# The first convolution's bias folded into W1_r and a shift of the normalised own rows

### What does this kernel compute?

```python
def _sage_conv(x, src, tgt, W_l, b, W_r):
    agg = _mean_aggregate(x, src, tgt, x.shape[0])
    return agg @ W_l + b + x @ W_r
...
h = jax.nn.relu(_sage_conv(x, src, tgt, W1_l, b1, W1_r))   # x is layernorm(input rows)
return _sage_conv(h, src, tgt, W2_l, b2, W2_r)
```

### What does the change do?

The bias b1 no longer enters as a product. For rows whose columns are shifted by one, (xn + 1) @ W = xn @ W + s, where s is the row of W's column sums. So with fold = b1 - s and W' = W1_r + fold / 256 in every row, (xn + 1) @ W' = xn @ W1_r + b1 up to terms that vanish: the columns of W' sum to b1, and a normalised row sums to zero. In the set-up, TensorE sums W1_r's columns with a ones tile, and VectorE forms fold and W'. In each group of stage A VectorE adds 1 to the shift of the own rows (own_shift), which ScalarE uses in the same normalisation as before. The four bias products of each group's output are gone. W1_r moves to the last place of the four weights, the bias tables have two rows in place of three, and some semaphores are merged.

```diff
-        convs = ("w1l", "w1r", "w2l", "w2r")
+        convs = ("w1l", "w2l", "w2r", "w1r")
...
+            gp.dma_start(b1_row[:, :], b1.rearrange("(a d) -> a d", a=1).broadcast_to([P, D])).then_inc(q["bias_ld"], 16)
-            for n, t in enumerate((b1, b2, fb2)):
+            for n, t in enumerate((b2, fb2)):
...
+            dve.wait_ge(q["w1r"], 1)
+            after(v.tensor_tensor(fold[:, :], b1_row[:, :], banks[3][:, 0:D], ALU.subtract), st)
+            w1r_stage = weights[convs.index("w1r")][2]
+            for k in range(KD):
+                part_k = w1r_stage[:, k * D:(k + 1) * D]
+                last = v.scalar_tensor_tensor(part_k, fold[:, :], 1.0 / D, part_k, ALU.mult, ALU.add)
+            last.then_inc(q["w1r"], 1)
...
                 dve.wait_ge(a["nmr"], g + 1)
+                v.tensor_scalar(own_shift[:, s, :], NMR[0:R, s, 0:TN], 1.0, None, ALU.add)
                 v.tensor_tensor(NMR[:, s, TN:], NMR[:, s, TN:], number, ALU.mult).then_inc(a["nme"], 1)
...
-                    last = s_.activation(XN[0:R, s, k, :], X[0:R, s, k, :], ACT.Identity, bias=NMR[0:R, s, k:k + 1],
+                    last = s_.activation(XN[0:R, s, k, :], X[0:R, s, k, :], ACT.Identity, bias=own_shift[:, s, k:k + 1],
                                          scale=RR[0:R, s, k:k + 1])
...
+            pe.wait_ge(q["w_ld"], 16 * len(convs))
+            w1r_stage = weights[convs.index("w1r")][2]
+            for k in range(KD):
+                last = t.matmul(banks[3][:, 0:D], ones[:, :], w1r_stage[:, k * D:(k + 1) * D], start=(k == 0), stop=(k == KD - 1))
+            last.then_inc(q["w1r"], 1)
...
             def dense(s, bias, wl, wr_, done):
                 for k in range(TN):
                     o = banks[4 + 2 * s + k // 2][0:R, (k % 2) * D:(k % 2) * D + D]
-                    t.matmul(o, ones_r[:, 0:R], bias_r[:, bias, :], start=True, stop=False)
+                    if bias is not None:
+                        t.matmul(o, ones_r[:, 0:R], bias_r[:, bias, :], start=True, stop=False)
                     for d in range(KD):
                         at = slice(R * k, R * k + R)
-                        three(o, XTH[:, s, d, at], XTL[:, s, d, at], w_hi[wr_][:, d, :], w_lo[wr_][:, d, :], False)
+                        three(o, XTH[:, s, d, at], XTL[:, s, d, at], w_hi[wr_][:, d, :], w_lo[wr_][:, d, :], False,
+                              bias is None and d == 0)
...
-                dense(s, 0, "w1l", "w1r", a["D"])
+                dense(s, None, "w1l", "w1r", a["D"])
...
-                dense(s, 1, "w2l", "w2r", b["D"])
+                dense(s, 0, "w2l", "w2r", b["D"])
```

More of the change, by code:

```diff
@@ L78, in gnn_ffn_kernel @@
         f2_hi, f2_lo = sb("f2_hi", [P, KH, D], f32r), sb("f2_lo", [P, KH, D], f32r)
[L79 to L82, removed]
+        bias_in = sb("bias_in", [2, 2, D])
+        bias_h = sb("bias_h", [2, 2, D])
+        bias_hi = sb("bias_hi", [2, 2, D], f32r)
+        bias_r = sb("bias_r", [P, 2, D], f32r)
+        b1_row, fold = sb("b1_row", [P, D]), sb("fold", [P, D])
         fb1_col = sb("fb1_col", [P, KH])
@@ L98, in gnn_ffn_kernel @@
         RT, RR, RP, NMR = (sb(n, [P, 2, TN + TE]) for n in ("RT", "RR", "RP", "NMR"))
+        own_shift = sb("own_shift", [R, 2, TN])
         wdot = sb("wdot", [R, 2, TN])
@@ L151, in gnn_ffn_kernel @@
         banks = [ctx.enter_context(nc.psum_tensor(f"ps_{i}", [P, 512], fp32)) for i in range(8)]
-        q = sems("q_", "dst_in src_in near_in pool_step pool_const bias_ld w_ld w_hi w_lo ends dram_out ends_in carries "
-                       "rest_set rest_out fix_ok fix_ga place listed carry_ld blk_last_ok blk_all blk_idx row_in lo_done lo_in rec_done rec_out dve_step near_set waited")
+        q = sems("q_", "w1r dst_in src_in near_in pool_const bias_ld w_ld w_hi w_lo ends dram_out ends_in carries "
+                       "rest_out fix_ok fix_ga place listed carry_ld blk_last_ok blk_all blk_idx row_in lo_in tables rec_out dve_step cleared waited")
         a = sems("a_", "x0 x1 rec0 rec1 rec2 rec3 st0 st1 ga0 ga1 idx stats aggr sqrt rstd nmr nme xn gn S T A D hi lo h")
@@ L187, in gnn_ffn_kernel @@
         weights = [(w, KD, stage[:, n * KD * D:(n + 1) * KD * D], w_hi[c], w_lo[c])
-                   for n, (c, w) in enumerate(zip(convs, (W1_l, W1_r, W2_l, W2_r)))]
+                   for n, (c, w) in enumerate(zip(convs, (W1_l, W2_l, W2_r, W1_r)))]
         weights += [(F1, KD, stage[:, :], f1_hi, f1_lo), (F2, KH, stage[:, :], f2_hi, f2_lo)]
@@ L195, in _ @@
             sp.dma_start(src_i, src_blk).then_inc(q["src_in"], 16)
-            sp.wait_ge(q["near_set"], 1)
+            sp.wait_ge(q["cleared"], 2)
             sp.dma_start(near_i[1:R, 0:1], dst_blk[0:R - 1, EB - 1:EB]).then_inc(q["near_in"], 16)
@@ L208, in _ @@
             sp.dma_start(carry_in[:, :], carry_dram.rearrange("c p -> p c")).then_inc(q["carry_ld"], 16)
-            sp.wait_ge(q["rec_done"], 1)
+            sp.wait_ge(q["tables"], 1)
             sp.dma_start(rec[0:E, :].rearrange("(p j) w -> p j w", p=R), stat[:, :, :]).then_inc(q["rec_out"], 16)
             sp.dma_start(rec[E:E + EC, :], pad_rec[:, :]).then_inc(q["rec_out"], 16)
-            sp.wait_ge(q["rest_set"], 1)
+            sp.wait_ge(q["cleared"], 1)
             sp.dma_start(rest_dram.rearrange("(p a) w -> p (a w)", p=R),
                          no_row[:, 0:2 * (REST_OCTS + 1) * OCT]).then_inc(q["rest_out"], 16)
-            sp.wait_ge(q["lo_done"], 1)
+            sp.wait_ge(q["tables"], 2)
             sp.dma_start(lo_dram.rearrange("(p k) -> p k", k=TN), lo_i[:, :]).then_inc(q["dram_out"], 16)
@@ L353, in _ @@
             gp.memset(ident[:, :], 0.0)
-            gp.memset(tri[:, :], 1.0).then_inc(q["pool_step"], 1)
-            pool.wait_ge(q["pool_step"], 1)
+            gp.memset(tri[:, :], 1.0).then_inc(q["pool_const"], 1)
+            pool.wait_ge(q["pool_const"], 1)
             gp.affine_select(out=ident[:, :], in_=ident[:, :], compare_op=ALU.not_equal, fill=1.0, base=0,
@@ L532, in _ @@
                 v.memset(wg[k].bitcast(i32), N)
-            after(v.memset(no_row, N), q["rest_set"])
-            after(v.memset(near_i[:, :], -1), q["near_set"])
+            after(v.memset(no_row, N), q["cleared"])
+            after(v.memset(near_i[:, :], -1), q["cleared"])
             v.memset(pad_rec[:, 1:2], -FAR)
@@ L557, in _ @@
             after(v.tensor_copy(run_end[:, 2:3], to_end[:, 0:1]), q["ends"])
-            dve.wait_ge(q["pool_const"], 1)
+            dve.wait_ge(q["pool_const"], 2)
             dve.wait_ge(q["blk_all"], 1)
@@ L576, in _ @@
             v.tensor_copy(ones_r[:, :], ones[:, :])
-            v.tensor_scalar(bias_r[:, :, :].rearrange("p n d -> p (n d)"), iota_n[:, 0:1].broadcast_to([P, 3 * D]), 0.0, None, ALU.mult)
+            v.tensor_scalar(bias_r[:, :, :].rearrange("p n d -> p (n d)"), iota_n[:, 0:1].broadcast_to([P, 2 * D]), 0.0, None, ALU.mult)
             after(v.tensor_copy(bias_hi[:, :, :], bias_in[:, :, :]), st)
@@ L594, in _ @@
             dve.wait_ge(q["src_in"], 16)
-            after(v.tensor_copy(stat[:, :, 0].bitcast(i32), src_i), q["rec_done"])
+            after(v.tensor_copy(stat[:, :, 0].bitcast(i32), src_i), q["tables"])
             dve.wait_ge(q["row_in"], 16 * TN)
@@ L602, in _ @@
             after(v.scalar_tensor_tensor(lo_f[:, :], blk_f[:, :], float(EB), blk_cnt[:, :], ALU.mult, ALU.add), st)
-            after(v.tensor_copy(lo_i[:, :], lo_f[:, :]), q["lo_done"])
+            after(v.tensor_copy(lo_i[:, :], lo_f[:, :]), q["tables"])
             weight_low(len(convs))
@@ L723, in repair @@
             def repair(f, second):
-                CHUNK_STEPS, ROW_STEPS = (4 if second else 7), (21 if second else 13)
+                CHUNK_STEPS, ROW_STEPS = (4 if second else 7), (21 if second else 14)
                 dve.wait_ge(q["fix_ok"], 1)
@@ L777, in repair @@
                                                        ALU.subtract, ALU.mult)
-                            last.then_inc(f["row_in"], 1)
+                            step_(last)
+                            all_rows = XN[0:R, 0].rearrange("p k d -> p (k d)")
+                            v.tensor_scalar(all_rows, all_rows, 1.0, None, ALU.add).then_inc(f["row_in"], 1)
                         else:
@@ L1126, in _ @@
                     act.wait_ge(q["w_ld"], 16 * len(convs))
+                    if n == convs.index("w1r"):
+                        act.wait_ge(q["w1r"], 2)
                 s_.activation(hi[:, :, :].rearrange(flat), at, ACT.Copy).then_inc(q["w_hi"], 1)
@@ L1245, in _ @@
             pe.wait_ge(q["blk_last_ok"], 1)
-            pe.wait_ge(q["pool_const"], 1)
+            pe.wait_ge(q["pool_const"], 2)
             t.matmul(banks[0][0:R, 0:R], ones[0:1, 0:R], blk_last[:, :], start=True, stop=True).then_inc(q["blk_all"], 1)
+            pe.wait_ge(q["w_ld"], 16 * len(convs))
[3 more added lines that the diff above has]
+            last.then_inc(q["w1r"], 1)
             pe.wait_ge(q["place"], 1)
```

(8 more changed lines are left out.)

### What did one profiled run look like?

The page is one execution under the profiler, slowest core; times in us unless marked ns, Lnnn a source line. Parts: engine busy times, 40 slices in busy tenths (PEclk is TensorE's granted clock), DMA queues, the critical chain, the costliest instruction groups (busy, mean ns, idle before and its releaser), DMA issues.

```text
span 3399.3 us, 79121 instructions
## 1 busy us (share of the span) xinstructions
PE 3120.1 (92%) x24170; PEld 3007.2 (88%) x24171; DVE 2451.0 (72%) x7768; ACT 1722.5 (51%) x3532; POOL 2068.1 (61%) x2361
## 2 busy tenths in 40 slices
PE   0999999999989999999999916799999999999998
PEld 0999999999989999999999915688888888888887
DVE  5788878888757999999999975455656555565654
ACT  2888888888865666666666601122222222222222
POOL 3556556556536666565665407776766767676776
PEclk9999999999999999999999957899999999999999
DMA  4666666666658888888888801211121111111111
GB/s 105 169 179 181 188 183 184 180 186 180 186 147 209 238 238 234 234 240 239 238 235 234 217 23 19 33 40 46 38 48 38 45 41 43 43 40 47 37 40 22
DMA packets 471191, 447.33 MB, mean 132 GB/s; under 512 B 171805, under 2 KB 426277, under 8 KB 471153
## 3 DMA queue, kind: packets, MB, share of 16 engines
q1 hardware_dynamic: 342721, 259.26, 27.2%
q0 software_dynamic: 126032, 184.50, 22.2%
q10 hardware_dynamic: 2400, 3.15, 0.3%
HBM read 317.76 MB, written 130.78 MB: 132 GB/s over the span
## 4 chain that ended last, share of the span: by engine, by line
PE 62%; POOL 12%; issue 12%; DMA 8%; DVE 5%; POOLq 0%; ACT 0%; DVEq 0%; SPq 0%; ACTq 0%
PE ps L1271 13%; PE ps L1259 13%; PE ps L1258 13%; PE ps L1257 13%; PE ps L1264 7%; POOL sb_X L382 6%; DMA sb_X<-result,sb_ig 6%; POOL sb_SG L382 4%; PE ps L1278 3%; DVE sb_XN L1001 2%; POOL rest_rows L468 1%; DVE sb_G L1025 1%; DVE sb_G L923 1%; POOL sb_pool_scrap L348 0%; PE ps L1376 0%
## 5 line engine op out<-in xcount | busy, mean ns | idle before, releaser
L382 POOL DMA_INDIRECT sb_GB<-hidden,sb_idx x500 | 517.6, 1035 | 176.2 <-issue 176.2
L382 POOL DMA_INDIRECT sb_G<-in_x,sb_idx x500 | 514.7, 1029 | 176.4 <-issue 176.1
L650 DVE TENSOR_TENSOR sb_U<-ps,sb_U 128x500 fp32r<-128x500 f32 x800 | 501.6, 670 | 158.7 <-ACT sb_U L1080 157.0
L1080 ACT ACTIVATE sb_U<-ps 128x500 fp32r<-128x500 f32 x800 | 436.5, 587 | 269.5 <-PE ps L1271 195.8
L1271 PE MATMUL ps<-sb_S,sb_GB 128*128 128x100 f32 x4000 | 481.2, 276 | 27.2 <-ACT sb_GB L1099 19.6
L1230 ACT ACTIVATE sb_GL<-ps,sb_fb_col 128x500 f32<-128x500 f32 x416 | 282.4, 679 | 441.1 <-PE ps L1411 430.6
L1271 PEld LDWEIGHTS ps<-sb_S,sb_GB 128*128 128x128 f32 x4000 | 468.7, 194 | 28.5 <-issue 17.6
L1257 PE MATMUL ps<-sb_f_hi,sb_U 128*125 128x256 f32 x1664 | 470.7, 283 | 3.6 <-DVE sb_U L1017 3.6
L1259 PE MATMUL ps<-sb_f_hi,sb_U 128*125 128x256 f32 x1664 | 470.2, 283 | 0.0
L1258 PE MATMUL ps<-sb_f_lo,sb_U 128*125 128x256 f32 x1664 | 468.9, 282 | 0.0
L1223 ACT ACTIVATE sb_CTH<-ps 128x500 fp32r<-128x500 f32 x106 | 56.9, 586 | 640.7 <-PE ps L1264 640.7
(11 more groups left out here) (272 smaller groups left out, 8948.9 us busy)
## 6 DMA issues: line engine op xcount, KB each, us to landing
sb_X<-in_x SPq DMA_DIRECT2D x200, 448.0 KB
hidden<-sb_O SPq DMA_DIRECT2D x100, 448.0 KB
sb_XN<-hidden SPq DMA_DIRECT2D x100, 448.0 KB
result<-sb_O SPq DMA_DIRECT2D x100, 448.0 KB
sb_X<-in_x SPq DMA_DIRECT2D x200, 52.0 KB
sb_edge_tab<-edge_records SPq DMA_DIRECT2D x500, 2.0 KB
sb_G<-in_x,sb_idx POOLq DMA_INDIRECT x500
sb_GB<-hidden,sb_idx POOLq DMA_INDIRECT x500
```

Of the source, the lines that this page charges most:

```text
L382: gp.indirect_dma_start(out=out_t[:, j], out_offset=None, in_=table, in_offset=bass.IndirectOffsetOnAxis(ap=offsets[:, j:j + 1], axis=0), ...
L650: v.tensor_tensor(lo[:, s, d, :], banks[bank][:, 0:GN], hi[:, s, d, :].bitcast(fp32), ALU.subtract).then_inc(e["lo"], 1)
L1080: s_.activation((XTH if own else ATH)[:, s, d, :], banks[bank][:, 0:GN], ACT.Copy).then_inc(e["hi"], 1)
```

### What were the times without the change?

| | |
|---|---|
| median of 3 runs | 3401.03 us (3400.32 to 3401.62) |
| the profiled execution | 3401.07 us, span 3399.3 us |
| TensorE busy over the span | 3120.1 us (92%) |
| VectorE, ScalarE, GpSimd busy | 2451.0, 1722.5, 2068.1 us |
| share of line 1278 (bias products of stages A and B) in the chain of work that ended last | 3% |
| first aggregation on TensorE in stage A | 76.80 us from the start |
| mean granted TensorE clock | 0.972 of full speed |

### What did the forecast say?

TensorE was taken to bound stage A, with the G buffer's ring a close second limit; about 8.85 us a group saves 38 us and set-up adds 1: 3401 - 38 + 1 = 3364 us, 8 times in 10 between 3354 and 3378.

### Faster or slower?

About level: a run takes 0.26% less time than it did.

| | before | after |
|---|---|---|
| median | 3400.68 us (3397.96 to 3402.68, 10 runs) | 3391.52 us (3386.64 to 3396.18, 10 runs) |
| ratio | | 0.9974, 95% interval 0.9964 to 0.9983 |
| the profiled execution, its span | 3401.07 us, 3399.3 us | 3396.18 us, 3394.4 us |
| a group of stage A, from 200 to 800 us | 9.217 us | 9.203 us |
| first aggregation on TensorE | 76.80 us | 78.09 us |

The kernel is 9 us faster (0.26%) where 37 us were forecast. The profiled execution is the slowest of its ten, so the two spans differ by 4.9 us only.

What follows compares the result with a forecast made beforehand.

Steps and rivals of the forecast that it cites:

- the four bias products: Stage A on TensorE: removing four of a group's 80 products saves 0.46 us, 46 us over the 100 groups.
- the ring of the gather buffer: Stage A: a buffer of G goes round in two groups, 18.46 us, with little slack; a second limit close to TensorE's.
- The ring's estimate of 8.73 us: Stage A: without ScalarE's 1.0 us wait for TensorE, the G buffer's round takes 17.5 us, 8.73 us a group.
- the 0.1 us that the forecast added for the ring: Stage A: two close limits and varying landings make a group about 8.85 us, where TensorE alone would need 8.77.
- The added shift on VectorE: Stage A: a tiny VectorE instruction that falls into waits; no time counted for it.
- The set-up: Before the edge records: three VectorE instructions add 1.2 us, smaller bias tables give part back; +1 us counted.
- The way to a slower kernel: Stage A: starving TensorE loses full clock, 9.64 us a group, end near 3442 us; thought unlikely, slower 0.03.

### Why was the prediction wrong?

**The main cause: SyncE's instruction stream holds stage A at 9.2 us a group.** SyncE issues, for each group of 500 rows, two loads of own rows, two stores and five transfers of edge records, whose starts it first reads from a table into registers; that read alone takes 2.58 us in the median. One such round takes about as long as TensorE's work on a group did before the change, 9.217 us, to within 0.05 us. So when TensorE's share fell by four products, the group went only to 9.203 us, and SyncE waited for nothing any more. With the register read and what goes with it, 4.4 us in each group, taken out of the changed kernel (starts from the loop counter, all other engines alike) a group took 8.727 us and the kernel 3349.4 us, 42 us less than the 3391.5 us measured. The same edit in the kernel before gave 9.215 us a group and 3396.4 us, next to nothing.

- *That the four bias products cost 0.46 us a group, 46 us in all, on the path.* Right in size: with SyncE freed in both kernels the change is worth 47.0 us. TensorE did bound stage A before.
- *That the second limit is the ring of the gather buffer (gather, statistics, normalisation, next gather), close to TensorE's, so that a group comes out at about 8.85 us and the kernel at 3364 us.* This is the step that failed: the sum counted two limits, TensorE and the ring, and put a third, SyncE's round of issues and its register read, at nothing without a reason. That round held the group at 9.203 us. The ring's estimate of 8.73 us did no harm: with SyncE freed the group went to 8.727 us with TensorE never idle, so the 0.1 us that the forecast added for the ring was not needed. And with one gather of five left out of the changed kernel, which shortens the ring by 1.3 us in two groups, a group still took 9.117 us, 3384.9 us in all, with a chain that over 40 us consisted of SyncE's instructions alone; the 0.09 us that it gained lie in SyncE's register read, 2.57 us on average and 2.47 us in that run, and not in a wait on the ring.
- *What could have been read beforehand.* The page has no busy time for SyncE, and the chain of the kernel before followed TensorE through stage A. The waits of SyncE's queue would have shown it: 2.8 us of wait in the 600 us of the steady stretch, so SyncE had less than 0.05 us a group to give, and with SyncE's instructions as they are the stage could gain no more than that.
- *The added shift on VectorE, forecast to fall into waits.* Right: the added instruction stood in the run at 8.727 us a group in which TensorE was never idle, so it costs nothing there.
- *The set-up, forecast at 1 us.* The first aggregation came 1.3 us later (1.0 us in two other runs with this set-up), but that this is near the forecast is partly luck. The added instructions took 1.2 us as forecast and the smaller bias tables gave 0.9 us back, 0.3 us in all; the rest came from transfers that landed later, which the forecast did not count and whose cause is not shown.
- *The way to a slower kernel, that TensorE loses its full clock when it starves.* It did not: the granted clock from 200 to 800 us stayed 1.00 although TensorE was idle for 18 us.
- *Where the measured 9 us came from.* In the profiled execution stage A ends 4.4 us earlier: the first group starts 1.3 us later, TensorE gains 4.9 us in the first eleven groups, for which SyncE has loaded records ahead, nothing in the 88 groups after that, and 1.0 us in the last outputs, when SyncE has no more records to load. This execution was the slowest of ten; the other 4 to 5 us of the medians' difference are within the spread of the runs (3386.6 to 3396.2 us), and no trace shows them.

That SyncE's pace carries over was also shown from the other side: one more 2 KB transfer a group, which lengthens SyncE's round by 0.48 us, brought the changed kernel to 9.659 us a group, 0.46 us more, and to 3434.0 us.

The Trainium skill's page "Perfetto Trace Analysis", section "What "DMA-bound" means", lists the issuing engine's sequencer as a limit of its own, to be known by a track of solid DMA slices. By that rule one would look at SyncE here; but the trace agrees only in part: nine issues of 0.34 to 0.38 us fill little more than a third of the 9.2 us, and the register read and the gaps fill the rest. The Trainium skill's page "DMA: Bandwidth & Descriptors", section "Issuing engines are not separate DMA queues", says that issuing from several engines saves only the issue time, "which is usually small relative to the DMA itself". Here the issues and the register read together are what the stage waits for; with the read gone, SyncE had 2.4 us a group to spare (162.7 us of waits in 69 groups).

What stays open: why the chain of the changed kernel runs through the landing of the gathers although SyncE sets the pace. In the program VectorE takes the statistics of the own rows ahead of those of the edges, and one square root serves both, so a late load of own rows also delays the normalised edges and with them the next gather; VectorE's wait for own rows grew from 16.4 to 80.4 us in 600 us. That this couples the two is argued, not shown.

### What carries over to other kernels?

Before work is taken from the engine that is never idle, look for every engine that would bind next, and that includes the one that only issues transfers: it has no busy time on the page, so read its waits. An issuing engine that never waits, or waits for some hundredths of a microsecond in a group, is a limit at today's pace, however idle it looks. Registers that it reads from tables are the first thing to move: here 42 us hung on one read a group and the register instructions around it. That merging its small transfers helps as well is to be expected from the 0.46 us that one more of them cost, but it was not tried. When a chain runs through a gather's landing, a run that shortens that ring tells whether it is the cause or only the last to arrive.

### What did the runs show of the hardware that was not expected?

In the kernel after, a read of five numbers from an on-chip table into SyncE's registers took 0.73 us at its first use (at 55.05 us), and 0.70 to 3.90 us, 2.58 in the median, in stage A; five issues of 2 KB transfers take 2.67 us together. The Trainium skill's page "DMA: Bandwidth & Descriptors", section "Latency and other measured facts", gives about 600 ns as the floor of a tensor_load; the shortest here, 695 ns, agrees with a floor, and the median is about four times as long. What makes it longer in stage A was not tried.
